# GpSimd in place of VectorE for the f16 low parts of the gelu tiles in chunks 0 to 2

### What is the reference?

```python
h = layernorm(x) * (1 + ca) + sa
x = x + ga * mamba(h)            # conv, silu, scan over 16 states, gate, W_out, residual, layernorm
h = layernorm(x) * (1 + cb) + sb
x = x + gb * ffn(h)

def ffn(x):
    xn = layernorm(x)
    abel = gelu(xn @ aw1 + ab1) @ aw2 + ab2            # 256 -> 1024 -> 256
    h = gelu(xn @ ew1[e] + eb1[e])                     # six experts, 256 -> 512 -> 256
    moe = sum_e w[e] * (h @ ew2[e] + eb2[e])           # w: softmax of the two best logits
    nonabel = moe @ expm(gens[0]) @ ... @ expm(gens[3])
    gate = sigmoid([abel, nonabel] @ gc_w + gc_b)
    return x + abel * (1 - gate) + nonabel * gate
```

### What does the change do?

VectorE made the low parts of odd pairs from pair 8 on in the first three chunks (four in each), and of all odd pairs in the last chunk (eight): twenty in all. After it VectorE makes only the eight of the last chunk. The other twelve are made by GpSimd in the slot of their own pair, after the running sum of that slot; on VectorE they stood one slot later, between the two scans. The waits of ScalarE and TensorE follow from the same function.

```diff
         def low_by_v(m, p):
-            return p % 2 == 1 and (m == NC - 1 or p >= PAIRS // 2)
+            return p % 2 == 1 and m == NC - 1
```

### What does the profiler show before the change?

The page is one execution under the profiler, slowest core; times in us unless marked ns, Lnnn a source line. Parts: engine busy times, 40 slices in busy tenths (PEclk is TensorE's granted clock), DMA queues, the critical chain, the costliest instruction groups (busy, mean ns, idle before and its releaser), DMA issues. The chain is left out here.

```text
span 479.2 us, 7292 instructions; the slowest of 8 cores (466.7 to 479.2 us)
## 1 busy us (share of the span) xinstructions
PE 379.0 (79%) x2416; PEld 300.4 (63%) x2416; DVE 353.8 (74%) x619; ACT 306.4 (64%) x704; POOL 239.8 (50%) x229
## 2 busy tenths in 40 slices
PE   3098685678998678999797897776798988898992
PEld 3057564557777556778575685565576867677781
DVE  2056999944568787989999988999998998333333
ACT  1137664677998587897575889578267572284721
POOL 2004254766379554757756675496348582122400
PEclk9999795767888776888787899899879999799998
DMA  8881211313031000000000000000000000000000
GB/s 216 227 195 3 89 44 44 90 45 130 4 127 47 0 0 2 1 1 1 0 3 1 1 2 1 23 0 2 0 1 1 24 2 1 0 2 23 0 2 22
DMA packets 21825, 16.52 MB, mean 34 GB/s; under 512 B 9622, under 2 KB 18972, under 8 KB 21788
## 3 DMA queue, kind: packets, MB, share of 16 engines
q1 hardware_dynamic: 19340, 13.96, 10.9%
q10 hardware_dynamic: 2448, 2.10, 1.4%
HBM read 15.00 MB, written 1.05 MB: 33 GB/s over the span
## 5 line engine op out<-in xcount | busy, mean ns | idle before, releaser
L552 POOL TENSOR_TENSOR y<-y,ring 128x512 f32<-128x512 f32 x63 | 81.2, 1288 | 41.6 <-DVE ring L1374 41.4
L759 PE MATMUL hp<-xn,w1h 128*128 128x256 f16 x512 | 94.5, 296 | 9.4 <-issue 7.0
L1010 ACT ACTIVATE full<-hp,b 128x256 f32<-128x256 f32 x128 | 61.4, 479 | 51.9 <-PE hp L759 48.4
L494 POOL TENSOR_TENSOR hid<-full,hid 128x512 f16<-128x512 f32 x44 | 51.8, 1179 | 64.1 <-ACT hid L1011 64.0
L1368 DVE TENSOR_TENSOR_SCAN ring<-ring,state,u_bank 128x256 f32<-128x256 f32 x96 | 69.0, 736 | 4.4
L759 PEld LDWEIGHTS hp<-xn,w1h 128*128 128x128 f16 x512 | 52.0, 106 | 25.1 <-issue 8.4
L1011 ACT ACTIVATE hid<-hp,b 128x256 f16<-128x256 f32 x128 | 61.6, 481 | 0.0
L1362 DVE TENSOR_TENSOR u_bank<-dtx,bc_bank 128x512 f32<-128x512 f32 x64 | 44.0, 688 | 19.1 <-PE bc_bank L644 19.1
L911 ACT ACTIVATE ring<-dts,neg_a 128x256 f32<-128x256 f32 x128 | 54.9, 496 | 1.6
L759 PE MATMUL hp<-xn,w1l 128*128 128x256 f16 x256 | 54.0, 296 | 0.0
L780 PE MATMUL ep<-weh,hid 128*128 128x256 f16 x192 | 48.7, 290 | 2.3 <-DVE na L1272 2.3
(11 more groups left out here) (243 smaller groups left out, 814.4 us busy)
## 6 DMA issues: line engine op xcount, KB each, us to landing
stg<-in_L_ffn_ew_dram SPq DMA_DIRECT2D x12, 512.0 KB, 3.5
stg<-in_L_ffn_aw_dram SPq DMA_DIRECT2D x4, 512.0 KB, 8.2
xr<-in_L_attn_x_dram SPq DMA_DIRECT2D x4, 256.0 KB, 8.3
ring<-in_L_wmod_dram SPq DMA_DIRECT2D x1, 1024.0 KB, 7.8
out_dram<-nr SPq DMA_DIRECT2D x4, 256.0 KB, 2.2
ring<-in_L_wmod_dram SPq DMA_DIRECT2D x1, 512.0 KB, 5.9
ring<-in_L_attn_W_in_dram SPq DMA_DIRECT2D x1, 512.0 KB, 6.6
hid<-in_L_ffn_gens_dram ACTq DMA_DIRECT2D x2, 256.0 KB, 5.9
```

What stands on the lines that cost most here:

```text
L494: G.tensor_tensor(hidl[:, j % 4, mm, :], full[:, p % FULL, :, :], hidh[:, j % 4, mm, :], ALU.subtract).then_inc(s_hlo_p, 1)
L552: G.tensor_tensor(y[:, sc % 2, :, :], y[:, sc % 2, :, :], product(i), ALU.add).then_inc(s_y, 1)
L759: last = M(o, wpart[:, k, ms], xpart[:, k, :], start=(i == 0), stop=(i == 5))
L1010: A(full[:, p % FULL, tile, :], src, ACT.Gelu, bias=b1[:, h:h + 1], scale=1.0 / WS)
```

### How fast was the old version?

| what | value |
|---|---|
| time, median of 3 runs | 480.19 us (478.51 to 482.63) |
| profiled execution, its time | 480.82 us |
| span of its slowest core (core 5) | 479.2 us; all cores 466.7 to 479.2 us |
| PE (TensorE) busy | 379.0 us, 79% |
| DVE (VectorE) busy | 353.8 us, 74% |
| ACT (ScalarE) busy | 306.4 us, 64% |
| POOL (GpSimd) busy | 239.8 us, 50% |
| low parts on VectorE (L1256) | 20, 21.2 us |
| low parts on GpSimd (L494) | 44, 51.8 us |

### What was expected?

It took VectorE to set the pace around the change, but to wait at L1220 for GpSimd's rstd; 1.5 + 0.5 - 1.2 gave about 0.8 us slower, so no change: 481.0 us, range 476.0 to 485.0.

### What happened to the run time?

New time over old: 0.9936, so faster.

The changed kernel takes 478.08 us (median of 21 runs, beside 482.18 us of the kernel before, also 21 runs): a ratio of 0.9936, 95% interval 0.9914 to 0.9958, 0.64% faster. A run that the comparison set aside, as disturbed or as over 1.5% above the fastest of its kernel, is in no ratio here, and the text gives the times of such runs where only a few others remain.

What follows compares the result with a forecast made beforehand.

Steps and rivals of the forecast that it cites:

- a sum of waits: Whole kernel: chunk 1 loses 1.5 us, chunk 2 loses 0.5, chunk 0 gains 1.2; about 0.8 us slower, so no change.
- Chunk 0, forecast 1.2 us gained: L1220 after chunk 0's low parts: GpSimd idles 3.6 us, 4.6 more moves rstd from 245.1 to about 246.5; 1.2 gained.
- a credit that the prediction gave to chunk 1 alone: Chunk 1's stretch: about 1.4 us off GpSimd's slowed operations, which get shorter without VectorE's low parts.
- Chunk 1, forecast 1.5 us lost: L1220 after chunk 1's low parts: GpSimd has no idle time; 4.6 us more, less about 1.4, puts rstd at about 331.7.
- Chunk 2, forecast 0.5 us lost: Ahead of chunk 2's L1220: last low part, 0.69 us on VectorE, becomes 1.15 on GpSimd; 1.6 saved nearly pays.
- the 0.8 forecast: Whole kernel: the three chunks' waits, 1.5 + 0.5 - 1.2, make it about 0.8 us slower.

### Why was the prediction wrong?

It forecast 481 us, no change, as a sum of waits: VectorE gains nothing from doing less where it must wait for GpSimd's rstd, which L1220, its first operation on the residual norm, needs. The kernel came out 0.64% faster, with a time inside the range given. The waits together came out close to the forecast; what decided the sign was a term that the sum did not have, TensorE's clock. The step that failed is this silent one: that TensorE's speed stays as it was while its pauses move.

The stages named here run on VectorE from the gate product (L1419) to L1220, from there to xn (the low part of the normalised input, L1250), from xn to the next gate product, and from the last xn to the end, the tail. Their lengths come from one profiled execution of each kernel, on eight cores.

**The main cause.** The low parts of feed-forward chunk 1, moved alone, gave 475.1 us and a ratio of 0.989, although VectorE reached its L1220 no sooner (22.7 us after the gate product, 22.5 before). What their move removed is a fall of TensorE's granted clock from 1.0 to 0.5 at the third chunk's xn, where TensorE is the engine waited for: the stage behind it took 31.5 us on all 24 cores of the three kernels that moved chunk 1 (alone, with chunk 0, and with chunks 0 and 2), and on 21 of 48 cores of the kernels that did not (34.8 on nearly all others). With chunk 1 alone the tail was short, too: 60.0 us on seven cores, where a run of the unchanged kernel had 61.3 to 63.1 on six. To this chunk 0 adds VectorE's relief, 3.1 us less 1.0. Moved without those of chunk 2, the two give a ratio of 0.985 in two runs (473.0 and 473.5 us; the other four took 482.1 to 485.7), so chunk 2 takes back about 4 us, a figure that rests on these two runs and on the tail: 63.3 us on every core of the whole change, 60.0 on seven of eight without chunk 2.

By these stages a core that had the fall at the third xn gains 3.3 us there and loses up to 2 in the tail, and one that had none loses 3.3 us in the tail. This fits the times: the average core hardly moved (472.5 us, before 472.6 to 474.0), the spread between cores shrank (standard deviation 2.8 us, before 4.7 to 4.9), and the slowest core, which is the metric, gained.

**Chunk 0, forecast 1.2 us gained: mis-sized.** The step was that GpSimd's 4.6 us of new work find 3.6 us of idle time and put the rstd 1.4 us later (the two figures leave 1.0). From the first low part (225.18 before, 223.38 after) to the end of the rstd (245.13, 243.18) it was 19.95 us before and 19.8 after: besides the idle time, L531 and L536 fell from 1.7 to 1.3 us each once VectorE made no low parts beside them, a credit that the prediction gave to chunk 1 alone. So L1220 gained its whole slack behind the rstd, 2.9 us, and a little more.

**The running sum beside L1220: missing.** When the rstd is what VectorE waits for, GpSimd's next operation, the running sum, starts with L1220, which then takes 1.87 us instead of 0.86. That gave back 1.0 us in chunk 0 and up to 1.0 in chunk 1. The Trainium skill, page "GPSIMD Engine Reference", section "1. Specifications", says that GpSimd's way to SBUF is shared with VectorE and that VectorE's instructions with two inputs in SBUF contend with it; L1220 is one, and the trace agrees: in chunk 2, with no addition beside it, it took 0.88 us.

**Chunk 1, forecast 1.5 us lost: right as a wait** (0.2 to L1220, then up to 1.0), but not as a time. A delay of 4.5 us on GpSimd ahead of the same rstd, with the low parts left on VectorE, cost 2.1 us up to L1220 and made the kernel 0.46% slower: GpSimd's queue sets L1220 there, as the prediction said.

**Chunk 2, forecast 0.5 us lost: mis-sized, and its consequence missed.** The stage up to L1220 took 1.05 us more (19.3 against 18.25) and the next 0.2. The prediction charged GpSimd with the last low part only; all four stand in its queue ahead of the rstd, and its 2.3 us of idle time there were gone (core 5). With VectorE held 3.94 us, TensorE waited 2.75 us at a stretch, its clock fell there and again at the last xn, and the tail took 63.3 us on every core of the whole change.

**The sum.** The waits alone, by the medians of an unchanged run: 3.1 gained, and 1.1, 0.2, 1.0, 1.1 and 0.2 lost, about 0.5 us slower. That this is close to the 0.8 forecast is partly luck: the three chunks were off by 0.3 to 0.8 us each, and the errors cancel. On the slowest cores of two executions (479.2 us unchanged, 475.8 changed) chunk 0's stage up to L1220 gave 3.7 us, the stage at the third xn 3.3, and so did the one from the second xn to the next gate product; the rest lost some 7. This last gain did not show with chunks 0 and 1 moved, in a kernel that is the same up to there, and therefore goes with the execution.

**What stays open** is why chunk 1 removes that fall. The longer wait that it makes for TensorE is not enough: the delay that made a wait of 5.55 us kept the fall on seven of eight cores. But the delay also kept a TensorE pause of 1.2 us ahead of L1220 that is gone on all 24 cores with chunk 1 moved, so VectorE's relief does reach TensorE there. Over all nine profiles, read in windows of 1 us, the fall at the third xn goes with the end of the earlier fall, behind L1220. On 25 of the 26 cores that had it, the earlier one had ended 8.7 to 9.5 us ahead of that xn; on the 46 that had none it ended 3.8 to 8.1 us ahead, or was missing (three cores). With chunk 1 moved it was 6.6 to 7.8 us. No experiment set this time by itself, so it is not shown as the cause. The Trainium skill, page "TensorE: Matmul & The Clock Gate", section "What's actually happening", says that the gate goes by how busy TensorE was lately and that its count is not aligned with the start of a kernel. The unchanged kernel's run agrees: the same program gave 31.5 us on two cores and 34.8 on six.

### What carries over to other kernels?

Before you take work from the busy engine, look at what it waits for next: if that comes from the engine that gets the work, the relief is spent on the wait, up to the slack measured there (here 2.9 us in one stretch and 1.9 in another). Then look where TensorE will pause after the change and whether it is waited for right behind the pause: a fall to half its clock right behind L1220, where VectorE set the pace, cost nothing (16.65 us to the third xn with it and without it), and one at that xn, where TensorE did, cost 3.3 us. Measure a bundle of equal moves one by one: here two of three helped, and the third took back about half.

### What was not expected of the hardware?

- The same operation on VectorE (L1220, two of 128x256) took 0.86 us by itself and 1.87 us beside a 128x512 addition on GpSimd.
- Equal programs on eight cores take one of a few lengths in a stage, 31.5 or 34.8 us, by whether the granted clock falls from 1.0 to 0.5 behind a pause in which TensorE was busy for 2 of 4 us; with such falls the cores of one unchanged run took 462.7 to 479.2 us.
- In the two kernels with TensorE's pause of 2.75 us at the end of chunk 2 the tail took over 63 us on all ten cores that had no fall at the third xn, and 60.0 us on all six that had one.
